# Path attention: only the transposed inverse is updated, VectorE turns it by 32x32 blocks, and the next batch's strips are made during the solve

### Which function is being tuned?

```python
strict = idx[:, None] > idx[None, :]
incl = idx[:, None] >= idx[None, :]
Mw = jnp.where(strict, jnp.einsum('bhtd,bhsd->bhts', wh, wh) * bh[..., None], 0.0)
rhs = jnp.where(strict, jnp.einsum('bhtd,bhjd->bhtj', wh, kh) * bh[..., None], 0.0)
Bmat = jax.scipy.linalg.solve_triangular(Mw + jnp.eye(t, dtype=Mw.dtype), rhs, lower=True)
qk = jnp.einsum('bhid,bhjd->bhij', qh, kh)
qw = jnp.where(incl, jnp.einsum('bhid,bhtd->bhit', qh, wh), 0.0)
logits = (qk - jnp.einsum('bhit,bhtj->bhij', qw, Bmat)) * SCALE
logits = jnp.where(incl, logits, -1e+30)
p = jax.nn.softmax(logits, axis=-1)
o = jnp.einsum('bhij,bhjd->bhid', p, vh)
```

### What was edited?

`inv` and `invT` become tiles of their own. TensorE makes only the update of `invT`; VectorE subtracts it and then turns `invT` by 32x32 blocks into `inv`. The first strips yield only the transposed matrix and the negated `qw`, those of the right side only 64 columns with `k` read in place; `qwn` and its copy on ScalarE, and the copy of `k`, go away. The strips of batch b+1 against `wt` are issued between the products `y` and `z` of batch b, VectorE masks them there, and their tiles get two buffers. GpSimd works on two groups in one instruction, and takes over the subtraction of the maxima. Exponentials and what follows move down by a level. Below, the new lines of the core are shown; most of the lines that they replace stand in the kernel above.

```diff
-        mq, mr = sb("mt_and_qw", [P, G, 4, 2, T]), sb("m_and_rhs", [P, G, 4, 2, T])
+        mq, rhs = sb("mt_and_minus_qw", [P, 2, G, 4, 2, T]), sb("rhs", [P, G, 4, T])
         cT = sb("cT", [P, 2, G, 4, T])
-        both_inv, x = sb("inv_and_invT", [P, G, 2, 4, T]), sb("x", [P, G, 4, T])
-        inv, invT = both_inv[:, :, 0], both_inv[:, :, 1]
-        moving = sb("moving", [P, 2, G, 2, T])
+        inv, invT = sb("inv", [P, G, 4, T]), sb("invT", [P, 2, G, 4, T])
+        x = sb("x", [P, G, 4, T])
+        moving = sb("moving", [P, G, 2, T])
-        kt = sb("kt", [P, G, T])
-        sol = sb("sol", [P, G, 4, T])
-        y, z = sb("y", [P, G, 4, T]), sb("z", [P, G, 4, T])
-        qwn = sb("qwn", [P, G, 4, T])
+        y, z, sol = (sb(n, [P, G, 4, T]) for n in ("y", "z", "sol"))
...
+                def level(b, n):
+                    for h, gs in slots:
+                        pool.wait_ge(mq_sb, G * b + 2 * h + 2)
+                        g_.tensor_tensor(cT[:, (NL * b + n) % 2, gs], mt_of(b, gs), pair(levelT[:, n, :]), ALU.mult
                                          ).then_inc(level_ready, 1)
...
+                def first_inverse(b):
+                    for h, gs in slots:
+                        g_.tensor_tensor(invT[:, b % 2, gs], mt_of(b, gs), pair(firstT[:]), ALU.mult).then_inc(first_step, 1)
+                        pool.wait_ge(first_step, 2 * b + h + 1)
+                        g_.tensor_tensor(invT[:, b % 2, gs], invT[:, b % 2, gs], pair(ident_c[:]), ALU.add
+                                         ).then_inc(firstT_ready, 1)
...
+                def shift(b):
+                    pool.wait_ge(max_done, b + 1)
+                    g_.tensor_tensor(prob[:], prob[:], mx[:].unsqueeze(2).broadcast_to([P, 16, T]), ALU.subtract
+                                     ).then_inc(shifted, 1)
...
+                def batch(b):
+                    if b:
+                        pool.wait_ge(x_ps, G * NI * b)
+                    level(b, 0)
+                    first_inverse(b)
+                    if b:
+                        pool.wait_ge(z_ps, G * b)
+                    level(b, 1)
+                    if b:
+                        shift(b - 1)
+                        pool.wait_ge(log_ps, G * b)
+                    spread(qt, q[:, :, at(b)]).then_inc(qt_ready, 1)
+                    pool.wait_ge(x_ps, G * (NI * b + 1))
+                    level(b, 2)
+                    if b + 1 < B:
+                        spread_w(b + 1)
+                    pool.wait_ge(x_ps, G * (NI * b + 2))
+                    level(b, 3)
+                    if b + 1 < B:
+                        spread_wb(b + 1)
+                    pool.wait_ge(x_ps, G * (NI * b + 3))
+                    level(b, 4)
+                    if b:
+                        pool.wait_ge(o_ps, b)
+                    g_.tensor_tensor(vt[:], v2[:, b:b + 1, :].rearrange("p a (h c) -> p (a h) c", c=16
+                                                                        ).unsqueeze(2).broadcast_to([P, 8, 2, 16]),
                                      half_mask[:].unsqueeze(1).unsqueeze(3).broadcast_to([P, 8, 2, 16]), ALU.mult
                                      ).then_inc(vt_ready, 1)
+                spread_w(0)
...
+                def mq_strips(b):
+                    pe.wait_ge(moving_ready, b + 1)
+                    pe.wait_ge(wt_ready, b + 1)
+                    if b >= 2:
+                        pe.wait_ge(ot_sb, KD * (b - 1))
+                    if b:
+                        pe.wait_ge(x_sb, G * NI * b)
                     for j in range(4):
                         for g in range(G):
+                            mm = mmul(ps[:, g, j * P:(j + 1) * P], wt[quad[g], j, :, :].rearrange("p a t -> p (a t)"),
+                                      moving[quad[g], j, :, :].rearrange("p a t -> p (a t)"), start=True, stop=True)
                             if j == 3:
...
+                def rhs_strips(b):
+                    if b:
+                        pe.wait_ge(sol_sb, G * b)
+                    pe.wait_ge(wbt_ready, b + 1)
                     for j in range(4):
+                        for g in range(G):
+                            mm = mmul(ps[:, 4 + g, j * T:(j + 1) * T], wbt[quad[g], j, :, :].rearrange("p a t -> p (a t)"),
+                                      k[quad[g], j, at(b)], start=True, stop=True)
+                            if j == 3:
+                                mm.then_inc(rhs_ps, 1)
...
+                def logits_from_solution(b):
+                    pe.wait_ge(sol_sb, G * b + G)
                     for g in range(G):
+                        for j in range(4):
+                            for rows in half:
+                                mm = mmul(ps[rows, g, j * T:(j + 1) * T], mq[rows, b % 2, g, j, 1, :], sol[rows, g, j, :],
+                                          start=False, stop=True, skip_group_check=True)
+                        mm.then_inc(log_ps, 1)
...
+                def batch(b):
+                    if b:
+                        logits_from_keys(b - 1)
+                        rhs_strips(b)
+                        logits_from_solution(b - 1)
                     for n in range(NI):
                         for g in range(G):
+                            pe.wait_ge(level_ready, 2 * (NL * b + n) + g // 2 + 1)
+                            pe.wait_ge(inv_ready, G * (NI * b + n) + g + 1)
                             if n == 0:
+                                pe.wait_ge(*((log_sb, G * (b - 1) + g + 1) if b else (mq_sb, g + 1)))
+                            if b and g == 2 and n == 2:
+                                pe.wait_ge(pt_sb, 2 * b)
+                            if b and g == 2 and n == 3:
+                                pe.wait_ge(o_sb, b)
+                            small(g, 0, cT[:, (NL * b + n) % 2, g], inv[:, g]).then_inc(x_ps, 1)
                         for g in range(G):
                             if n == 0:
+                                pe.wait_ge(rhs_sb, G * b + g + 1)
+                            pe.wait_ge(x_sb, G * (NI * b + n) + g + 1)
+                            small(4 + g, 0, x[:, g], invT[:, b % 2, g]).then_inc(t_ps, 1)
+                        if b and n:
+                            (turn_probs, weigh, turn_out)[n - 1](b - 1)
                     for g in range(G):
+                        pe.wait_ge(invT_sb, G * (NI * b + NI - 1) + g + 1)
+                        small(4 + g, 0, invT[:, b % 2, g], rhs[:, g]).then_inc(first_ps, 1)
+                    if b + 1 < B:
+                        mq_strips(b + 1)
+                    pe.wait_ge(level_ready, 2 * NL * (b + 1))
                     for g in range(G):
+                        pe.wait_ge(first_sb, G * b + g + 1)
+                        small(4 + g, 4 * T, cT[:, (NL * b + NL - 1) % 2, g], y[:, g]).then_inc(z_ps, 1)
                     for g in range(G):
+                        pe.wait_ge(z_sb, G * b + g + 1)
+                        small(4 + g, 0, invT[:, b % 2, g], z[:, g]).then_inc(w_ps, 1)
...
                 def move(b):
-                    for n, src in enumerate((wb, q, w, k)):
+                    for n, src in enumerate((wb, q)):
+                        mv = a.activation(moving[:, :, n, :], src[:, :, at(b)], ACT.Copy)
                     mv.then_inc(moving_ready, 1)
...
+                        if b and n == 1:
                             exponentials(b - 1)
                             probs_turned(b - 1)
+                        if b + 1 < B and n == 2:
+                            act.wait_ge(mq_ps, G * b + G)
+                            move(b + 1)
+                    if b:
+                        out_turned(b - 1)
...
+                def mq_out(b):
                     for g in range(G):
+                        dve.wait_ge(mq_ps, G * b + g + 1)
+                        v.tensor_tensor(mq[:, b % 2, g], ps[:, g, :].rearrange("p (j a c) -> p j a c", j=4, a=2),
+                                        mq_mask[:].unsqueeze(1).broadcast_to([P, 4, 2, T]), ALU.mult).then_inc(mq_sb, 1)
+                def turn_inverse(b, g):
+                    v.transpose(flatter(inv[:, g]), flatter(invT[:, b % 2, g])).then_inc(inv_ready, 1)
+                def first_inverse(b):
+                    for g in range(G):
+                        dve.wait_ge(firstT_ready, 2 * b + g // 2 + 1)
+                        turn_inverse(b, g)
+                def rhs_out(b, g):
+                    dve.wait_ge(rhs_ps, G * b + g + 1)
+                    v.tensor_tensor(rhs[:, g], low(4 + g), four(below[:]), ALU.mult).then_inc(rhs_sb, 1)
+                def log_out(b, g):
+                    dve.wait_ge(log_ps, G * b + g + 1)
+                    v.scalar_tensor_tensor(prob[:, 4 * g:4 * g + 4, :], low(g), 0.25, four(causal[:]),
+                                           ALU.mult, ALU.add).then_inc(log_sb, 1)
+                def maxima(b):
                     dve.wait_ge(log_sb, G * b + G)
```

(178 more changed lines are left out.)

33 lines of the change are left out of this document (4 added, 29 removed).

### Where does the old version spend its time?

One profiled execution on the slowest core, in us unless ns is written; L12 is line 12 of the kernel. 1 busy time (PEld: TensorE's weight loads), 2 busy tenths in 40 slices (PEclk: granted clock), 3 DMA queues, 4 the chain that ended last, 5 costly groups with the idle time before them and its releaser, 6 DMA issues. The chain is left out here.

```text
span 2979.3 us, 79011 instructions
## 1 busy us (share of the span) xinstructions
PE 2530.0 (85%) x35280; PEld 1835.2 (62%) x35280; DVE 1785.9 (60%) x2577; ACT 1074.4 (36%) x1606; POOL 753.6 (25%) x964
## 2 busy tenths in 40 slices
PE   5898988889879799888888869875988899988598
PEld 2555555556555455455555545533888889988487
DVE  4665656566553444499999958248566665564500
ACT  2444444444442111355555531234333333332111
POOL 6910000000000000033323340030666655663200
PEclk9999999999987699899999979888999999998699
DMA  2101010000000011322323210000000000000131
GB/s 73 39 21 39 21 39 21 24 36 21 21 8 16 11 37 37 80 81 73 96 67 84 68 49 0 0 28 7 4 4 4 3 4 4 4 4 3 57 141 43
DMA packets 23576, 101.89 MB, mean 34 GB/s; under 512 B 4824, under 2 KB 9837, under 8 KB 16494
## 3 DMA queue, kind: packets, MB, share of 16 engines
q1 hardware_dynamic: 23278, 97.31, 10.1%
HBM read 96.25 MB, written 1.05 MB: 33 GB/s over the span
## 5 line engine op out<-in xcount | busy, mean ns | idle before, releaser
L609 DVE TENSOR_TENSOR xa_probT<-psum,xa_minus_max_spread 128x2048 f32<-128x2048 f32 (+1 forms) x112 | 239.6, 2139 | 162.0 <-PE psum L353 161.5
L592 DVE TENSOR_REDUCE xa_minus_max_parts<-psum 128x4 f32<-128x1600 f32 (+1 forms) x128 | 233.9, 1827 | 165.5 <-PE psum L334 165.5
L522 ACT ACTIVATE xa_probT<-xa_probT,zero_column 128x2048 f32<-128x2048 f32 (+1 forms) x112 | 210.6, 1880 | 271.4 <-DVE xa_probT L609 271.3
L1264 POOL TENSOR_TENSOR tk_exp_all<-tk_exp_all,tk_exp_left 128x577 f32<-128x577 f32 x64 | 121.0, 1890 | 354.2 <-ACT tk_exp_left L1385 354.2
L2002 POOL TENSOR_TENSOR pa_cT<-pa_mt_and_qw,pa_levelT 128x256 f32<-128x256 f32 x256 | 192.5, 785 | 64.2 <-PE psum L2036 64.2
L2174 ACT ACTIVATE pa_x<-psum 128x256 f32<-128x256 f32 x256 | 98.4, 384 | 304.1 <-PE psum L2036 291.2
L2250 DVE TENSOR_TENSOR pa_inv_and_invT<-pa_inv_and_invT,psum 128x512 f32<-128x512 f32 x192 | 132.1, 688 | 121.6 <-PE psum L2036 121.6
L701 POOL MEMSET la_v<- 128x512 f32 x1 | 0.5, 526 | 730.3 <-remote 730.3
L324 PE MATMUL psum<-xa_wv,xa_ctxT 64*128 64x256 f32 x1248 | 179.5, 395 | 3.3 <-ACT xa_v L515 2.2
L334 PE MATMUL psum<-xa_kT,xa_qb 32*128 32x400 f32 (+1 forms) x1024 | 125.4, 559 | 66.4 <-DVE xa_probT L609 45.2
L2036 PE MATMUL psum<-pa_inv_and_invT,pa_cT 64*64 64x64 f32 x4096 | 151.3, 235 | 33.7 <-DVE pa_prob L2211 30.1
(11 more groups left out here) (471 smaller groups left out, 5040.7 us busy)
## 6 DMA issues: line engine op xcount, KB each, us to landing
xa_ctxT<-in_xa_ctx SPq DMA_DIRECT2D x16, 1344.0 KB, 5.7
tk_ctx<-in_ctx SPq DMA_DIRECT2D x16, 1248.0 KB, 5.4
tk_ctxT<-in_ctxT SPq DMA_DIRECT2D x16, 1200.8 KB
ec_w<-in_ec_w SPq DMA_DIRECT2D x16, 1024.0 KB, 6.8
m_gate_up<-in_m_gate_up SPq DMA_DIRECT2D x17, 256.0 KB, 2.6
m_down<-in_m_down SPq DMA_DIRECT2D x17, 128.0 KB, 2.5
ff_w<-in_ff_w SPq DMA_DIRECT2D x2, 1024.0 KB
x_resident<-in_x SPq DMA_DIRECT2D x1, 1024.0 KB, 4.8
```

The costliest lines, as they stand in the source:

```text
L522: a_(o, o, ACT.Exp, bias=core.zero[0:w]).then_inc(e_done, 1)
L592: v_.tensor_reduce(part[:, :, n // 4, n // 2 % 2 + 2 * (n % 2)], ps[:, 0:4, 0:z - a], AX.X, ALU.max, negate=True).then_inc(m_used, 1)
L609: v_.tensor_tensor(o[:, :, 0:chunks], got[:, :, 0:chunks], shift[0:w, h].rearrange("p j r n -> p (j r) n").unsqueeze(2).broadcast_to([w, 8 ...
```

### How long did it take before?

| | us |
|---|---|
| median of 3 runs (lowest, highest) | 2987.51 (2981.04, 2992.98) |
| the profiled execution's own time | 2980.99 |
| its span | 2979.3 |
| busy: TensorE matmul, its weight load | 2530.0, 1835.2 |
| busy: VectorE, ScalarE, GpSimd | 1785.9, 1074.4, 753.6 |
| mean granted TensorE clock, as a share of full speed | 0.923 |

### Faster or slower?

Run time went down by 3.2%.

The changed kernel takes 2884.89 us (median of 4 runs, 2881.94 to 2893.43) against 2984.28 us for the kernel before in the same comparison: a ratio of 0.9675, 95% interval 0.9654 to 0.9697, 99.4 us less, or 6.2 us for each of the 16 batches. The mean granted clock hardly moves (0.923 before, 0.926 after).

What follows compares the result with a forecast made beforehand. TensorE was taken to bound path attention, busy 37.4 of 41.0 us a batch, with a hole at each head. -5.6 - 2.5 + 3 = -5.1 us a batch, 82 us over 16, gave 2987.5 - 82 = 2906 us, range 2860 to 2948.

Steps and rivals of the forecast that it cites:

- three sets: TensorE's products in path attention: 12 sets of 64 matmuls a batch instead of 15, at 1.87 us each, 5.6 us saved.
- The head: Last solve product to next batch's first product, 13.0 us: earlier strips, masking and narrower right side save 2 to 3 us.
- The reason given: At the batch's head VectorE, in order, waits for GpSimd's four-step first inverse (1.04 us or more each), so part stays.
- the new waits: In the levels: update and turn take VectorE 3.6 us against TensorE's 3.7; sums and division add 1 us in three levels.
- The way to the other side: In the levels: a 1.3 us turn makes VectorE need 6.9 us a level against TensorE's 3.7, giving 3067 us; slower 0.08.

### Why was the prediction right in its main term and wrong in another?

The forecast was 2906 us, 82 us less; the kernel took 2885, 99 us less. It had three terms a batch: 5.6 us saved by three sets (64 matmul instructions each) fewer on TensorE, 2.5 us saved at the batch's head, and 3 us lost to new waits in the levels, -5.1 us together. The head is the stretch from the end of a batch's last solve product to the end of the next batch's first product; the rest of a batch is the four levels of doubling and the solve. In the batches read, one before and one after, the terms came to -5.6 for the sets, -3.1 for the head, +1.1 for the strips that now stand in the solve, and +1.5 for new losses, -6.1 us together.

**The main cause is the products that TensorE no longer makes.** In the kernel before, TensorE made the update of the inverse and of its transpose, and the stretch of the levels and the solve had no hole: 27.99 us busy of 27.99. A set of products started 1.87 us after the one before it, so three sets were 5.6 us of the batch. With the turn alone (VectorE's transpose of the inverse by 32x32 blocks, in place of those products) put into the kernel before, the time fell from 2978.7 to 2898.4 us, 80 us or 5.0 us a batch; with the removed products put back, unused, into the changed kernel, it rose by 75 us, 4.7 us a batch. Two experiments from either end give nearly the same size, so the step was right, and it alone is about four fifths of the gain.

**The head was right, close in size, but one thing was left out.** It was forecast to shrink by 2 to 3 us with the first strips and their masks moved into the solve of the batch before. It went from 13.03 to 9.96 us in the batches read, and from 12.8 to 10.1 us on average over 15. That range was a guess and not a sum from rows, so the close hit is partly luck. And the sum had no term for the strips' 1.1 us on TensorE, which left the head only to stand in the solve: net of them the head gave 2.0 us. The reason given, that part of the hole stays because VectorE waits for GpSimd's first inverse, was right. In a variant of the changed kernel in which GpSimd makes the first inverse ahead of the first level's mask products, TensorE's wait for the batch's first product fell from 2.85 to 0.41 us and the time by another 45 us.

**The wrong term was that of the new waits: 3 us forecast, 1.5 us measured, of which 1.0 us is waiting.** The step was that subtraction and turn, some 0.9 us a group, nearly fill TensorE's 3.7 us a level, so that sums and division cost another 1 us in each of three levels. In the trace after, a subtraction and a turn start 0.78 us after the pair before, 3.1 us a level, and the sums and the division fit between one level's last turn and the next level's first update. What waits is the second level: the maxima (1.22 us) stand ahead of the first level's updates on VectorE, as a batch of the changed kernel whose clock stayed full shows (timeline of VectorE, then of TensorE, then the busy time of this batch's levels and solve):

```profile
2544.03 1.22 DVE L2262 TENSOR_REDUCE pa_mx<-pa_prob 128x16 f32<-128x1024 f32 x1
2545.32 0.42 DVE L2287 TENSOR_TENSOR pa_invT<-pa_invT,psum 128x256 f32<-128x256 f32 x1
2545.78 0.45 DVE L2244 STREAM_TRANSPOSE pa_inv<-pa_invT 128x256 f32<-128x256 f32 x1
2546.15 0.38 DVE L2287 TENSOR_TENSOR pa_invT<-pa_invT,psum 128x256 f32<-128x256 f32 x1
2546.56 0.45 DVE L2244 STREAM_TRANSPOSE pa_inv<-pa_invT 128x256 f32<-128x256 f32 x1
2546.93 0.38 DVE L2287 TENSOR_TENSOR pa_invT<-pa_invT,psum 128x256 f32<-128x256 f32 x1
```

```profile
2544.62 2.06 PE L2051 MATMUL psum<-pa_invT,pa_x 64*64 64x64 f32 x64
2546.49 2.92 PE L2051 MATMUL psum<-pa_inv,pa_cT 64*64 64x64 f32 x64
2549.21 2.06 PE L2051 MATMUL psum<-pa_invT,pa_x 64*64 64x64 f32 x64
```

```profile
2544.82:2569.32 24.50, 24.29 (x702) 23.13 (x697) 16.92 (x39) 11.22 (x28) 15.32 (x13) 1.00 0.02 4
```

There the second level's first set takes 2.72 us to the next start (2546.49 to 2549.21) instead of 1.87: four groups at VectorE's pace, 0.85 us lost. The levels and the solve take 24.50 us, 1.0 us more than the 23.5 us that 27.99 - 5.6 + 1.1 gives. The batch read first took 24.98 us at a mean granted clock of 0.96, so the other 0.5 us of its 1.5 goes with TensorE's clock: after the 2.85 us of idle at the head the granted clock was 0.50 from 2334 to 2336, and the sets that ran then were longer.

**The way to the other side did not arise.** It asked for a turn of 1.3 us; a turn took 0.44. The Trainium skill ("VectorE: DVE Perf Modes", The three transpose paths) says that VectorE's transpose turns 32x32 blocks, each by itself, and gives 311 ns for a 128x128 tile in bf16; here a turn of 128x256 in fp32 took 440 ns, another size and type, so the two times can't be set against each other. Blocks are enough here since the inverse is only made for diagonal blocks of 32 rows.

**The parts do not add up one by one, and the forecast did not see that.** The turn alone is worth 80 us and the strips' move 65 us (undone alone it put the time at 2946.6 us, against 2881.9), together far more than the 97 us between 2978.7 and 2881.9. What else the change does costs the difference, 48 us (2946.6 against 2898.4). The traces show where: in the head. Over 15 batches it averages 15.4 us with the strips back at the head and 12.2 us with the turn alone, 3.2 us a batch or 48 us. Before, VectorE made the first inverse itself from the strips of the right side, and GpSimd only its transpose; now VectorE has to wait for GpSimd's and turn it. With the strips at the head VectorE idles 4.04 and 1.79 us for it in the batch read. Most of what the strips' move is worth lies in hiding this longer chain. The other pieces (keys read in place, narrower right side, two groups per GpSimd instruction) were not run alone, so what each of them adds or takes is not shown.

### What carries over to other kernels?

Where one engine runs a stretch without a hole, price its instructions by the distance of their starts and look for an engine with slack that can derive one result from another: a turn of 0.44 us on VectorE replaced 0.47 us of TensorE's products for each group, and most of it came through (5.0 of 5.6 us a batch with the turn alone). When a producer moves to another engine, follow the new chain to the next batch's first instruction: here it ran through GpSimd, was hidden in part by starting the strips earlier, and exchanging two steps on GpSimd gave another 45 us. Test a change of several parts by adding one part to the kernel before as well as by undoing one in the kernel after; the two differ where the parts hide each other.

### What did the runs show of the hardware?

The turn did not slow down beside GpSimd, while an addition of two SBUF tiles did. In the changed kernel 17 of the 256 turns, which read one SBUF tile, ran while GpSimd stood idle and took 445 to 446 ns; the 225 that ran with GpSimd at work throughout took 401 to 449 ns. In the kernel before, the addition that made the first inverse took 709 to 922 ns in 48 of 64 cases, with GpSimd at work beside it. The other 16 took 424 to 427 ns: each began 26 to 33 ns ahead of an addition on GpSimd, which then took 978 to 987 ns instead of the 724 to 790 of GpSimd's other 48. So in each pair one of the two was held up. The Trainium skill ("GPSIMD Engine Reference", Key points) says that GpSimd shares SBUF interfaces with VectorE and contends with VectorE's instructions that have two SBUF inputs or run in a 2-port perf mode; the additions agree with that, and the turns show no such contention.

TensorE's clock often fell around the hole at the head. These are the granted clocks (seventh number of a line) in two-microsecond windows of the changed kernel:

```profile
2330.00:2332.00 2.00, 0.65 (x16) 0.65 (x17) 2.00 (x7) 0.00 (x0) 2.00 (x2) 1.00 0.00 0
2332.00:2334.00 2.00, 2.00 (x48) 1.91 (x46) 1.97 (x5) 1.08 (x3) 0.21 (x1) 0.72 0.04 8
2334.00:2336.00 2.00, 2.00 (x43) 2.00 (x41) 1.02 (x3) 0.46 (x2) 1.47 (x1) 0.50 0.00 0
2336.00:2338.00 2.00, 2.00 (x68) 2.00 (x65) 1.93 (x6) 0.26 (x1) 2.00 (x3) 0.92 0.02 4
```

In this batch it falls from 2.4 to 1.2 GHz when the products have already begun again, so the sets behind the hole pay, 3.01 us instead of 2.06. The hole does not decide it alone: in the batch of the changed kernel whose levels start at 2544.62, the hole was 2.85 us, as long as in this one, and the clock stayed at 1.00. With the strips back at the head the clock fell while TensorE still stood idle (0.51 from 2363 to 2365, with TensorE busy for 0.00 us), and a set of 64 for the logits took 3.40 us in a batch where the clock was about 0.56, and 2.08 us in one where it was 1.00. With the first inverse made first and a hole of 0.4 us, the granted clock was 1.00 in all 15 batches: shortening a hole paid a second time there.
